# Attention scores of two heads in row tiles of 64, without moves of q and k, on three shared pairs of PSUM banks

**Profile.** How to read it: one execution, slowest core, us unless ns; L and a number is a source line. 1 busy time by engine, 2 the same in 40 slices (tenths; PEclk the granted TensorE clock), 3 DMA queues, 4 the chain that set the end, 5 groups by cost and what they waited for, 6 DMA issues and landing times.

```text
span 1135.4 us, 19464 instructions
## 1 busy us (share of the span) xinstructions
PE 1029.2 (91%) x6590; PEld 612.5 (54%) x6590; DVE 768.4 (68%) x1251; ACT 613.2 (54%) x1163; POOL 641.4 (56%) x339
## 2 busy tenths in 40 slices
PE   4696699899989999999999999999999989998868
PEld 3575355555554555455546554655465545653446
DVE  8668677657766676667666766676658675756575
ACT  4755354655475537554665466545644564544644
POOL 4303156675667556846683667466846684575730
PEclk9995599999999999999999999999999999998989
DMA  8023320242024201510150106020512042200311
GB/s 245 2 75 77 90 57 1 56 112 57 1 57 112 55 0 43 123 39 17 25 141 20 35 3 145 20 53 0 141 26 55 0 117 50 56 1 0 106 44 38
DMA packets 40137, 65.19 MB, mean 57 GB/s; under 512 B 6720, under 2 KB 12064, under 8 KB 39840
## 3 DMA queue, kind: packets, MB, share of 16 engines
q1 hardware_dynamic: 40096, 64.64, 22.4%
HBM read 13.24 MB, written 1.05 MB: 13 GB/s over the span
## 4 chain that ended last, share of the span: by engine, by line
PE 69%; DVE 12%; ACT 8%; DMA 4%; issue 4%; SPq 2%; POOL 1%; ACTq 0%; DVEq 0%; POOLq 0%
PE psum L832 18%; PE psum L849 13%; PE psum L772 10%; PE psum L851 9%; ACT psum L1095 5%; DMA k_sides<-parts 4%; PE psum L759 3%; PE psum L815 3%; PE psum L698 2%; PE psum L802 2%; PE psum L788 1%; PE psum L855 1%; DVE row_max L1348 1%; DVE xn L1195 1%; ACT probs L1121 1%
## 5 line engine op out<-in xcount | busy, mean ns | idle before, releaser
L546 POOL TENSOR_TENSOR rowacc<-probs,rowacc 128x1024 f32<-128x1024 f32 (+3 forms) x264 | 522.1, 1978 | 120.2 <-ACT probs L1121 105.8
L1121 ACT ACTIVATE probs<-psum 128x512 f32<-128x512 f32 (+3 forms) x640 | 315.2, 531 | 352.8 <-PE psum L851 195.4
L1348 DVE TENSOR_REDUCE row_max<-psum 128x2 f32<-128x1024 f32 (+3 forms) x320 | 333.1, 1063 | 130.2 <-PE psum L778 70.3
L849 PE MATMUL psum<-q_sides,k_sides 128*128 128x512 f32 (+3 forms) x640 | 276.1, 432 | 13.6 <-ACT probs L1121 12.6
L832 PE MATMUL psum<-probs,latent 128*64 128x512 f32 (+3 forms) x1280 | 276.5, 554 | 0.0
L851 PE MATMUL psum<-q_sides,k_sides 128*128 128x512 f32 (+3 forms) x640 | 237.6, 371 | 0.0
L849 PEld LDWEIGHTS psum<-q_sides,k_sides 128*128 128x128 f32 x640 | 123.2, 193 | 111.4 <-ACT probs L1121 51.3
L546 POOL TENSOR_TENSOR rowacc<-probs 128x1024 f32<-128x1024 f32 x24 | 57.3, 2386 | 192.6 <-ACT probs L1121 192.6
L772 PE MATMUL psum<-k_sides,q_sides 64*128 64x512 f32 (+3 forms) x640 | 140.9, 461 | 26.9 <-DMA k_sides<-parts 16.7
L1095 ACT COPY psum<-psum 32x512 f32<-32x512 f32 x256 | 141.4, 552 | 31.6 <-PE psum L759 24.0
L832 PEld LDWEIGHTS psum<-probs,latent 128*64 128x64 f32 x1280 | 79.4, 139 | 118.6 <-issue 89.3
(11 more groups left out here) (113 smaller groups left out, 959.9 us busy)
## 6 DMA issues: line engine op xcount, KB each, us to landing
q_sides<-parts SPq DMA_DIRECT2D x64, 256.0 KB, 3.6
k_sides<-parts SPq DMA_DIRECT2D x64, 256.0 KB, 3.7
q_sides<-parts SPq DMA_DIRECT2D x64, 128.0 KB, 3.6
k_sides<-parts SPq DMA_DIRECT2D x64, 128.0 KB, 2.9
f_sb<-in_L_ffn_f_dram SPq DMA_DIRECT2D x2, 2048.0 KB, 9.1
x_sb<-in_L_attn_x_dram SPq DMA_DIRECT2D x4, 256.0 KB, 3.5
cos_sb<-in_rope_cos_dram SPq DMA_DIRECT2D x4, 256.0 KB, 4.9
sin_sb<-in_rope_sin_dram SPq DMA_DIRECT2D x4, 256.0 KB, 6.6
```

Source lines behind the costliest of these rows:

```text
L546: nc.gpsimd.tensor_tensor(acc, slot[:, :, q0:512], before, ALU.add).then_inc(acc_done, 1)
L849: nc.tensor.matmul(psum[:, h, q0:512], k_twice[:, h, keys], q_split[:, h, cols], start=True, stop=False)
L1121: nc.scalar.activation(probs[:, (UNIT_START[b] + i) % 4, h, q0:512], psum[:, h, q0:512], ACT.Exp, scale=DH ** -0.5).then_inc(exp_done, 1)
L1348: nc.vector.reduce_max(row_max[:, :, tt, blk % 2, c:c + 1], psum[:, 2 + 2 * turn:4 + 2 * turn, 0:n], AX_X).then_inc(duo_free[turn], 1)
```

**Timings so far.**

- time, median of 3 runs: 1144.18 us
- profiled execution: its own time: 1137.76 us
- profiled execution: span: 1135.4 us
- PE (matmuls) busy: 1029.2 us, 91% of the span
- PEld (weight loads) busy: 612.5 us, 54%
- DVE (VectorE) busy: 768.4 us, 68%
- ACT (ScalarE) busy: 613.2 us, 54%
- POOL (GpSimd) busy: 641.4 us, 56%
- chain that ended last, by engine: PE 69%, DVE 12%, ACT 8%, DMA 4%, issue 4%

**Task.**

```python
# x: 2048 tokens x 128; 16 heads of 64, latent of 64; all float32
x = x + 0.5 * ffn(layernorm(x))           # 32 experts x 4 sets, expert choice in groups of 32 tokens
x = x + attention(layernorm(x))
x = x + 0.5 * ffn(layernorm(x))

def attention(x):
    q = x @ wq.T                          # 16 heads x 64
    latent = x @ w_kv_down.T              # 64
    k, v = latent @ w_k_up.T, latent @ w_v_up.T
    q, k = rope(q), rope(k)
    scores = q @ k.T / sqrt(64) + causal_mask
    return (softmax(scores) @ v).reshape(2048, 1024) @ wo.T
```

**Modification.**

- Split parts stay in the partitions in which VectorE makes them: head 0 in rows 0 to 63, head 1 in rows 64 to 127. The moves by DMA are gone. k has two sets of buffers, for even and odd pairs, and the loop over pairs is unrolled by two.
- A score is made of four products of 64 rows for each head (k_hi q_hi, k_hi q_lo, k_lo q_hi, ones x shift), the two heads in alternation in row tiles 0 and 64 of TensorE; the causal mask is added in four smaller matmuls, in halves of 64 rows, in place of two.
- Both heads' scores lie in one pair of banks and have one exponential of up to 1024 columns, in place of two of up to 512; `probs` has 8 slots in place of 4.
- Scores, maxima, projections and output projections share three pairs of banks, assigned to each place by a fixed schedule (`duo_of`).
- PLAN has another order, and the work before the first steps follows an order of its own (`OPENING`), in which latents are made in two halves.

```diff
 PLAN = [
 
-    [("shift 1, max 2 0 2", "max 2 1 0"), ("max 2 0 0", "max 2 2 0"), ("", "max 2 0 1"), ("rowsum", "outproj")],
-
-    [("proj 3 0", "split 3 0, proj 3 1"), ("rowsum, split 3 1", ""), ("", "max 2 1 1"), ("", "max 2 3 2"),
-     ("max 2 2 2", ""), ("max 2 3 1, max 2 2 1", "max 3 3 3"), ("", "max 2 3 0, out_weights"),
-     ("max 2 1 2", "colmax 2, shift 2, max 3 0 3, outproj")],
-
-    [("rowsum, max 3 1 1, weights 0", "max 3 0 0"), ("", "max 3 0 1"), ("", "max 3 1 0"),
...
+
+    [("proj 3 0", "split 3 0, proj 3 1"), ("rowsum", ""), ("split 3 1", "max 2 2 2"), ("", "max 2 3 0"),
+     ("max 2 1 1, max 2 3 1", ""), ("out_weights", "max 2 3 2, max 3 3 3"), ("", "max 2 2 1"),
+     ("max 2 1 2, colmax 2", "shift 2, max 3 0 3, outproj")],
+
...
+
+
+OPENING = ("turn 0, turn 1, proj 0 0, turn 2, proj 0 1, turn 3, proj 1 0, latents 0, split 0 0, proj 1 1, "
+           "split 0 1, split 1 0, split 1 1, latents 1, max 0 2 0, max 0 1 0, max 0 0 0, max 0 3 0, colmax 0, "
+           "shift 0, max 1 0 1, step 0, max 1 2 1, step 1, max 1 1 1, max 1 1 0, step 2, max 1 0 0, "
+           "max 1 3 1, max 1 2 0, proj 2 1, step 3, proj 2 0, split 2 1, split 2 0, max 1 3 0, colmax 1")
 
...
+
+def duo_of(at, p):
+
+    if at == TAIL:
+        return 1
+    if isinstance(p, int) and p == PAIRS - 1 and at[0] == NC - 1 and at[1] > 2 and at[2] < 0:
+        return 0
+    return DUO_IN_OPENING[at] if isinstance(p, int) and p < 0 else DUO_OF_PLACE[at]
 
...
-            unused = ab("unused", [P, 4, 512])
-            parts = ab("parts", [P, 2, 2, 2, 512], F32R)
-            hi, lo = parts[:, :, :, 0, :], parts[:, :, :, 1, :]
-            q_sides = ab("q_sides", [P, 2, 2, S], F32R)
-            q_split = q_sides[:, 0, :, :]
-            q_shift = q_sides[:, 1, :, :]
-            k_sides = ab("k_sides", [P, 2, 2, S], F32R)
-            k_twice = k_sides[:, 0, :, :]
-            k_ones = k_sides[:, 1, :, :]
+            k_even = ab("k_even", [P, 2, S], F32R)
+            free_for_ffn = ab("free_for_ffn", [P, 4, 512])
+            q_hi, q_lo = ab("q_hi", [P, S], F32R), ab("q_lo", [P, S], F32R)
+            k_odd = ab("k_odd", [P, 2, S], F32R)
+            k_his, k_los = (k_even[:, 0, :], k_odd[:, 0, :]), (k_even[:, 1, :], k_odd[:, 1, :])
+            shift_rows = ab("shift_rows", [P, S], F32R)
+            free_for_f1 = ab("free_for_f1", [P, 4, 512])
+            probs = ab("probs", [P, SLOTS, 2, 512])
             latent = ab("latent", [P, NT, LAT])
-            probs = ab("probs", [P, 4, 2, 512])
...
-            def move_split(blk, pair):
-
-                cols = slice(512 * blk, 512 * blk + 512)
-                for kind in range(2):
-                    at, p = proj_of(blk, kind, pair)
-                    sp.wait_ge(hi_ready, 8 * pair + 2 * blk + kind + 1)
-                    if kind == 0:
-
-                        wait(sp, scores_ready, 2 * (STEPS * pair - 16 + 4 * (blk + 1)))
-                    rows = [slice(64 * h, 64 * h + 64) for h in range(2)]
-                    for h in range(2):
-                        h_part = hi[rows[h], blk % 2, kind, :]
-                        to, of = ((q_sides[rows[h], :, h, cols], h_part.unsqueeze(1).broadcast_to([64, 2, 512]))
-                                  if kind == 0 else (k_twice[rows[1 - h], h, cols], h_part))
-                        sp.dma_start(to.bitcast(F32), of.bitcast(F32)).then_inc(qk_ready[blk], 16)
-                    sp.wait_ge(duo_free[duo_turn(at, p)], same_duo_before(at, p) + 1)
-                    for h in range(2):
-                        to, of = ((q_split[rows[1 - h], h, cols], lo[rows[h], blk % 2, kind, :]) if kind == 0 else
-                                  (k_sides[rows[h], :, h, cols], parts[rows[h], blk % 2, kind, :, :]))
-                        sp.dma_start(to.bitcast(F32), of.bitcast(F32)).then_inc(qk_ready[blk], 16)
...
+                return 2 * duo
+
+            def task(at, t, p, odd):
                 b = at[0]
                 pair = p + 1 if for_next(t, b) else p
+                k_hi = k_his[(odd + for_next(t, b)) % 2]
                 if t[0] == "proj":
 
                     _, blk, kind = t
...
                     heads = [slice(64 * h, 64 * h + 64) for h in range(2)]
                     for h, rows in enumerate(heads):
-                        last = nc.tensor.matmul(psum[:, bank + 1 - h, 0:n], q_split[rows, h, q0:q0 + P],
-                                                k_twice[rows, h, 512 * c:512 * c + n], start=True, stop=c < blk,
+                        last = nc.tensor.matmul(psum[:, bank + h, 0:n], q_hi[rows, q0:q0 + P],
+                                                k_hi[rows, 512 * c:512 * c + n], start=True, stop=c < blk,
                                                 tile_position=(64 * h, 0))
                     if c == blk:
                         for half in range(2):
                             for h, rows in enumerate(heads):
...
-            def scores(p, b, i):
-
+            def scores(p, odd, b, i):
+
+                k_hi, k_lo = k_his[odd], k_los[odd]
                 n = STEPS * p + UNIT_START[b] + i
                 q0 = 128 * max(i - 4 * b, 0)
                 cols = slice(512 * b + q0, 512 * b + 512)
                 keys = slice(P * i, P * i + P)
                 if i == 0:
 
-                    pe.wait_ge(qk_ready[b], 16 * QK_DMAS * (p + 1))
                     pe.wait_ge(shift_ready, 2 * (4 * p + b + 1))
-                for h in range(2):
-                    wait(pe, exp_done, 2 * n + h - 1)
-                    nc.tensor.matmul(psum[:, h, q0:512], k_twice[:, h, keys], q_split[:, h, cols],
-                                     start=True, stop=False)
-                    done = nc.tensor.matmul(psum[:, h, q0:512], k_ones[:, h, keys],
-                                            q_shift[:, h, cols], start=False, stop=i < 4 * b)
-                    if i >= 4 * b:
-
-                        done = nc.tensor.matmul(psum[:, h, q0:q0 + P], ident_bf[:, :],
-                                                causalT_bf[:, :], start=False, stop=True)
-                    done.then_inc(scores_ready, 1)
-
-            def pair_steps(p, first, last_pair):
+                duo = own_duo(step_at(b, i), counted_in(p, b))
+                diagonal = i >= 4 * b
+                heads = [slice(64 * h, 64 * h + 64) for h in range(2)]
+
+                for part, (k, q) in enumerate(((k_hi, q_hi), (k_hi, q_lo), (k_lo, q_hi), (None, shift_rows))):
+                    for h, rows in enumerate(heads):
+                        done = nc.tensor.matmul(psum[:, duo + h, q0:512], ones[rows, :] if k is None else k[rows, keys],
+                                                q[rows, cols], start=part == 0, stop=part == 3 and not diagonal,
+                                                tile_position=(64 * h, 0))
+                if diagonal:
+                    for half in range(2):
+                        for h, rows in enumerate(heads):
+                            done = nc.tensor.matmul(psum[:, duo + h, q0:q0 + 64 + 64 * half], half_ident[rows, half, :],
+                                                    half_causalT[rows, half, 0:64 + 64 * half], start=False,
+                                                    stop=half == 1, tile_position=(64 * h, 0))
+                done.then_inc(scores_ready, 1)
+
...
+                    task(at, t, -1, 1)
+            pair_steps(0, 0, True, False)
+            with pe.Fori(0, PAIRS // 2 - 1) as two:
+                pair_steps(2 * two + 1, 1, False, False)
+                pair_steps(2 * two + 2, 0, False, False)
+            pair_steps(PAIRS - 1, 1, False, True)
...
-                        row = LAT - LAT * h
-                        nc.scalar.mul(q_shift[row:row + 1, h, 512 * t[1]:512 * t[1] + 512],
+                        row = 64 * h
+                        nc.scalar.mul(shift_rows[row:row + 1, 512 * t[1]:512 * t[1] + 512],
                                       psum[row:row + 1, 7, :], -1.0).then_inc(shift_ready, 1)
...
             def exps(p, b, i):
                 n = STEPS * p + UNIT_START[b] + i
                 q0 = 128 * max(i - 4 * b, 0)
-                for h in range(2):
-                    if h == 0:
-
-                        wait(act, pv_done, n - 3)
-                        if not (isinstance(n, int) and n < 4):
-                            act.wait_ge(acc_done, accs_until(p, b, i - 4))
-                    act.wait_ge(scores_ready, 2 * n + h + 1)
-                    nc.scalar.activation(probs[:, (UNIT_START[b] + i) % 4, h, q0:512], psum[:, h, q0:512],
-                                         ACT.Exp, scale=DH ** -0.5).then_inc(exp_done, 1)
+
+                wait(act, pv_done, n - SLOTS + 1)
+                if not (isinstance(n, int) and n < SLOTS):
+                    act.wait_ge(acc_done, accs_until(p, b, i - SLOTS))
+                act.wait_ge(scores_ready, n + 1)
+                duo = duo_of(step_at(b, i), counted_in(p, b))
```

(93 more changed lines are left out.)

217 lines of the change are left out of this document (98 added, 119 removed), and 14 rows, old and new, of the table PLAN.

**Outcome.** The edit cost 4.1% of the run time.

The changed kernel takes 1188.55 us (median of 4 runs) against 1145.26 us for the kernel before: ratio 1.041, 95% interval 1.032 to 1.050. The profiled execution took 1189.05 us, its span is 1187.2 us.

What follows compares the result with a forecast made beforehand. The prediction took TensorE, busy 91% of the span, to set the pace in attention. It summed 1144 - 15 (waits) - 17 (tiles) - 6 (opening) = 1106 us, range 1070 to 1160 us.

Steps and rivals of the forecast that it cites:

- 15 from waits: Attention: of about 22 us that TensorE waits for moves of split q and k and for exponentials, 15 us come back.
- 17 from the tiles: Score steps in attention: step and maximum together take 1.47 against 1.56 us; 24 steps in 8 pairs save some 17 us.
- 6 in the opening: Opening, where TensorE waits 14.7 us for splits on VectorE: direct splits and the new order save about 6 us.
- off the path: One wide exponential on ScalarE: half the fixed cost, but ScalarE is busy 54% only, so no gain was counted.
- scores can run a step ahead in a third pair: Attention: scores run ahead of the exponential in a third pair of banks; part of the 15 us expected back.
- 24 x 0.09: 24 steps in each pair of heads, step and maximum together 1.47 against 1.56 us.
- The forecast's route to a slower kernel: Score steps: tile pairs overlap less, 0.43 us each, a step 1.72 us, ending near 1236 us; slower given 0.13.

**Why the prediction was wrong.**

The forecast was a gain of 38 us (15 from waits, 17 from the tiles, 6 in the opening); the measured change is a loss of 43 us (1188.55 against 1145.26).

**Main cause: the coupling of the two heads at the banks of the scores.** The two heads' tiles run side by side, so a step starts only when both heads' banks are free, and one exponential of 1024 columns frees both only at its end, 1.02 us after it began. Before, head 0's bank was refilled while head 1's exponential still ran. The kernel before, changed in nothing but that a step waits for both heads' exponentials and alternates their matmuls, takes 1201.1 us in place of 1145.2 (ratio 1.046, 1.041 to 1.052), and TensorE's waits for exponentials rise from 12.6 to 54.4 us; in the changed kernel they are 60.4 us. One wide exponential on top of the coupling costs another 21.7 us, although it takes 20.5 us of work off ScalarE; the forecast had put it off the path. The three shared pairs of banks give part of this back: with a pair of their own for the scores the changed kernel takes 1209.0 us, 20.5 more, of which about 10 lie between the first row sums and the last. No run takes the coupling out of the changed kernel, so how much of its 43 us is the coupling's isn't measured; there it is read from the same waits in the same places: in the units 1, 2 and 3 of all pairs of heads (blocks of 512 queries) TensorE waits 13.6, 13.8 and 30.0 us for exponentials, in the kernel before with coupled heads 16.4, 9.4 and 28.1, and in the kernel before 3.6, 0.3 and 8.8.

**The failed step: "scores can run a step ahead in a third pair".** The forecast took the waits for exponentials for something that the change would lessen, and counted 15 us back from these and from the moves together. The moves' waits did vanish, 16.7 us over the whole span. (In 300 to 900 us they had been the larger sum, 11.3 against 4.0 us, but not the more frequent, as the forecast says: 8 waits against 15.) The waits for exponentials grew by 47.8 us. A third pair helps only if it is empty and the scores are given it. A projection holds one through its copies on ScalarE and its split on VectorE, and the fixed schedule puts 24 of the 40 steps into the pair of the step just before, whose exponential they then wait for; unit 1, which begins with two projections, grew by 19.0 us in eight pairs of heads.

**A second term missed: the 17 us from the tiles.** The forecast priced a step of four pairs of tiles at 1.21 us against 1.13 us for four full matmuls, and saw the gain in a neighbouring maximum that no longer changes the tile's shape. The prices came out better than that: the trace has 1.04 us when a maximum follows (0.23 us for each pair after the first), and 1.12 us when another shape follows. But TensorE's busy time per pair of heads did not fall: 111.67 before and 111.57 us after, in two stretches of the same work. The term left the clock out: in these two stretches the time at the lower clock rose from 3.4 to 10.2 us, which costs up to 3.4 us, more than the 2.2 us that the forecast gains in a pair of heads (24 x 0.09). So a gain may be there and be taken back; no run shows it alone. The forecast's route to a slower kernel, pairs of tiles that overlap less, isn't what happened. With tiles put into the kernel before with coupled heads (two of the four products taken twice, the other two left out), the span grew by a further 24 us, and 17 of these lie in the five stretches in which the loop jumps back.

**Forgotten: the code.** With more and smaller matmuls, and two pairs of heads in one loop body, TensorE stands still at the jumps back, for a reason that nothing else in the profile explains. In the changed kernel it stood still for 1.85 and 2.38 us at a jump back; the two stretches with a jump took 59.4 and 59.2 us, most of those without 52.4. With TensorE's loop written out in full the span falls by 12.9 us (1174.3 against 1187.2; the median of the runs by 9.4 us, 1179.1 against 1188.6). With the loop of the kernel before unrolled by two and nothing else changed, the time grows by 8.7 us (ratio 1.010, 1.003 to 1.018), of which the stretches with a jump hold 2.1. The Trainium skill, in "Runtime: NRT & Kernel Launch", section "Instruction fetch mechanics", says that a taken branch to a page that isn't resident stops the engine until it is fetched, and gives TensorE room for 2048 instructions. The traces agree with the first: in the loops of attention the waits stand at the jumps, and none are left without them. That it is the fetch is the reading of the Trainium skill; the traces show where the waits stand, and that they go with the jumps. As to the size, one pair of heads has 666 + 665 = 1331 recorded matmuls and weight loads before, and a loop of one pair shows no such wait. With 858 + 857 = 1715 in the body (the kernel before with coupled heads and tiles) there is one wait at each jump; so there is with twice 1331 in the unrolled loop, and with twice 1715 in the changed kernel's loop there are two. Semaphore and register instructions aren't in these counts; no run here fixes the limit.

**Forgotten: the clock.** The granted clock fell from 0.956 to 0.930, that is from about 100 to 166 us at the lower of its two levels, 1.2 GHz. After a jump back in the changed kernel, at which TensorE had stood still for 1.85 and 2.38 us, matmuls of 384 columns follow each other in 0.32 us, against 0.18 us for undisturbed ones. But the stops aren't the larger part: with TensorE's loop written out the time at the lower clock between the first row sums and the last is still 88.7 us, against 112.6 us in the changed kernel and 37.5 before. Nor do the waits for exponentials bring it: with full matmuls, coupled heads have 54.6 us of it and coupled heads with a wide exponential 47.8, though TensorE is idle there for 76.5 and 97.9 us in place of 42.1. With tiles added to the coupled heads it is 95.6 us, and in all four kernels with tiles 88.7 or more. So in these traces the lower clock goes with the row tiles, or with the number of small matmuls that they bring; which of the two isn't shown. "TensorE: Matmul & The Clock Gate" of the Trainium skill, section "A second HAM failure mode: psum-queue depth-cycling", tells of a kernel whose short waits between groups of matmuls make the clock go up and down; the traces agree only in small part, as the longest waits stand beside one of the higher clocks. The clock's price is at most (1 - 0.930) x 1187.2 - (1 - 0.956) x 1135.4 = 33 us of the 52 us by which the span grew, and part of that falls into waiting time.

**The opening was right in direction:** 3.9 us less to the first row sums, against a forecast of 6.

**As a sum:** of the 51.8 us by which the span grew, 14.1 lie in the two stretches with a jump (12.9 us of span went when the loop was written out), 14.4 in units 1 and 3 of the last pair of heads, 13.8 in unit 1 of the other pairs, and the rest in smaller pieces. These shares tell where the time lies; coupling, clock and schedule act in the same places, and no run splits them.

**What stays open.** The last pair of heads alone grew by 5.2 us in unit 1 and 9.2 us in unit 3. There a special rule puts all scores of unit 3 from the fourth step on into one pair of banks, and the early work of the last feed-forward part waits 5.1 us for an output projection, while the waits for exponentials in its unit 3 did not grow (5.7 us before, 5.2 after); the kernel before with coupled heads lost 2.1 and 6.1 us in the same places. No run took this apart. Nor was a version tried in which the heads' row tiles get banks by halves, since side by side they need both.

**What to carry to other kernels.**

Merging two instructions into one wide one also merges the moments at which their inputs must be ready and their buffers come free; when the engine ahead of it is the bottleneck, price that moment, not the fixed cost saved on an engine that is half idle. A shared pool of buffers is as large as what its longest holder leaves, and helps only a user to whom the schedule really gives another buffer than the last time. In a loop on the bottleneck engine count the instructions of the body before it is unrolled or its matmuls are split, and look for unexplained waits at the jump back.

**What the runs showed of the hardware.**

- Two row tiles of 64 rows side by side, 512 columns of fp32r each, follow each other every 0.23 us in accumulating groups, as full matmuls of 512 columns do. A step of four such pairs took 1.04 us with a maximum in tiles of the same shape behind it, and 1.12 us with another shape behind it.
- A jump back in TensorE's loop with 3430 recorded matmuls and loads came with two waits of about 2 us each (1.85 and 2.38 us), the second in the middle of the first step, and made its stretch 6.9 us longer; with 2662 it was one wait of 2.0 to 2.3 us and 1.0 us more; with 1715, in a kernel whose heads were coupled, one wait of 2.1 to 2.4 us and 3.4 us more; with 1331 there was none.
- Coupling two instruction streams that had overlapped by halves cost 56 us of 1145, of which the waits in the trace are 42 us (54.4 - 12.6). Between the first row sums and the last TensorE's idle time grew by 34.4 us (42.1 to 76.5) and its busy time by 19.3 us (880.4 to 899.7) for the same matmuls.
- In the same stretch the clock was at its lower level for 37.5 to 54.6 us in the four kernels whose scores are full matmuls, and for 88.7 to 112.6 us in the four with row tiles.
